# Negated row maxima of an attention kernel: split out of PSUM by ScalarE and VectorE, and a new order of all steps

## What was changed

The maxima are now negated by the reduction itself, and the rounding to a high and a low part moves behind the transpose. TensorE transposes 8 columns of m_tok; ScalarE copies PSUM to the high part (rounded), VectorE subtracts that from PSUM into the low part, and the two parts go out in two transfers on the sync queue. "ng" is left only in layer 1, where it adds nan_col. nmT has one buffer for each lane, where it had one for each lane and half: ScalarE waits until the other half's two transfers have landed. The mask is the first load of ScalarE's queue, all six raw-context transfers are on the sync queue, most GpSimd loads are scheduled behind the first query product, some figures of the scheduler are changed, and ranks and load times come from a new search, so the order of steps differs on every engine.

```diff
-    ("vector", "mx"): 1.15, ("vector", "ng"): 0.43, ...
+    ("vector", "mx"): 1.15, ("vector", "ng"): 0.3, ("vector", "nm"): 0.4, ...
-WIRE_FREE_AT = 7.0
-FREE_AT = {"tensor": 5.4, "vector": 7.0, "scalar": 4.6, "gpsimd": 4.8, "sync": 4.6}
-LANDS = {**{("tensor", ("qp", 0, 0, c)): 5.4 for c in range(PAIRS)},
-         **{("scalar", ("kt", 0, 0, c)): 8.2 if c else 6.8 for c in range(PAIRS)}}
+WIRE_FREE_AT = 8.0
+FREE_AT = {"tensor": 5.5, "vector": 7.2, "scalar": 5.4, "gpsimd": 5.0, "sync": 5.4}
+LANDS = {**{("tensor", ("qp", 0, 0, c)): 5.5 for c in range(PAIRS)},
+         **{("scalar", ("kt", 0, 0, c)): 8.3 if c else 7.2 for c in range(PAIRS)}}
...
-BONUS = {('window', 'tensor'): 0.1, ('window', 'vector'): 0, ...
+BONUS = {('window', 'tensor'): 0.1, ('window', 'vector'): 0.1, ...
...
+        if n not in ("mask1", "xT1", "kraw1", "sides"):
+            first = first + [(T, ("qp", 0, 0, 0))]
...
-                p.add(V, ("ng", l, s, hs), "ng", [(V, ("mx", l, s, hs, t, sp)) for t in range(TT) for sp in range(2)])
-                p.add(T, step, "nm", [(V, ("ng", l, s, hs))], takes=("one", step))
-                p.add(A, step, "nm", [(T, step)], gives=[("one", step)])
-                p.add(Y, step, "dma", [(A, step)], kb=NM_KB)
+                found = [(V, ("mx", l, s, hs, t, sp)) for t in range(TT) for sp in range(2)]
+                if l == 1:
+                    p.add(V, ("ng", l, s, hs), "ng", found)
+                p.add(T, step, "nm", [(V, ("ng", l, s, hs))] if l == 1 else found, takes=("one", step))
+                p.add(A, step, "nm", [(T, step), (Y, ("nm", l, s, 0) if hs else ("nm", l - 1, s, 1))][:2 if l or hs else 1])
+                p.add(V, step, "nm", [(A, step)], gives=[("one", step)])
+                p.add(Y, step, "dma", [(V, step, 0.45)], kb=NM_KB, own=0.55)
...
-        nm_tok = sb("nm_tok", [P, LANES, 2, TT, 16])
-        nmT = sb("nmT", [16, LANES, 2, S], F32R)
+        nmT = sb("nmT", [8, LANES, 2, S], F32R)
...
-                for r in (0, 1):
+                for r in range(R_ROWS):
                     sp.dma_start(*raw_pairs(r, 0, 1)).then_inc(landed["kraw0_first"], 16)
                 sp.wait_ge(raw_cleared, 2)
-                for r in (0, 1):
+                for r in range(R_ROWS):
                     sp.dma_start(*raw_pairs(r, 1, PAIRS)).then_inc(landed["kraw0"], 16)
...
-                        sp.dma_start(q_stack[R_ROWS + PARTS * R_MAX::PARTS * LOW_ROW, s, 4 * hs:4 * hs + 4].bitcast(F32),
-                                     nmT[:, s, hs].bitcast(F32)).then_inc(max_rows[s][hs], 16)
+                        for low in range(2):
+                            if not past("sp", evac(step).sem, evac_count(step, 1 - low)):
+                                sp.wait_ge(evac(step).sem, evac_count(step, 1 - low))
+                            first = R_ROWS + PARTS * R_MAX + PARTS * LOW_ROW * low
+                            sp.dma_start(q_stack[first::HROWS, s, 4 * hs:4 * hs + 4].bitcast(F32),
+                                         nmT[:, s, low].bitcast(F32)).then_inc(max_rows[s][hs], 16)
...
+                act.dma_start(mask0_raw, dram["mask0"].partition_broadcast(MAX_ROWS)).then_inc(landed["mask0"], 16)
+                act.dma_start(xT(0), dram["xT"][0].rearrange("p f t -> p (f t)")).then_inc(landed["xT0"], 16)
                 act.dma_start(col[:], dram["cols"]).then_inc(landed["cols"], 16)
-                act.dma_start(xT(0), dram["xT"][0].rearrange("p f t -> p (f t)")).then_inc(landed["xT0"], 16)
-                act.dma_start(mask0_raw, dram["mask0"].partition_broadcast(MAX_ROWS)).then_inc(landed["mask0"], 16)
-
-                act.wait_ge(raw_cleared, 1)
-                act.dma_start(*raw_pairs(2, 0, 1)).then_inc(landed["kraw0_first"], 16)
-                act.wait_ge(raw_cleared, 2)
-                act.dma_start(*raw_pairs(2, 1, PAIRS)).then_inc(landed["kraw0"], 16)
...
-                        if not past("act", max_rows[s][step[3]], 16 * l):
-                            act.wait_ge(max_rows[s][step[3]], 16 * l)
-                        nc.scalar.activation(nmT[:, s, step[3]], d.rearrange("p a q -> p (a q)")[0:16, 0:S], ACT.Copy
-                                             ).then_inc(ev, 2)
+                        before, sent = max_rows[s][1 - step[3]], 32 * (l + step[3])
+                        if not past("act", before, sent):
+                            act.wait_ge(before, sent)
+                        nc.scalar.activation(nmT[:, s, 0], d.rearrange("p a q -> p (a q)")[0:8, 0:S], ACT.Copy
+                                             ).then_inc(ev, 1)
...
-                        nc.vector.tensor_reduce(found, pair_ps[:, UNIT["pair", step]], AX.X, ALU.max
+                        nc.vector.tensor_reduce(found, pair_ps[:, UNIT["pair", step]], AX.X, ALU.max, negate=True
                                                 ).then_inc(taken(step).sem, 1)
...
-                        if l == 1:
-                            for t in range(TT):
-                                ins = nc.vector.tensor_scalar(high[:, t].bitcast(F32R), found[:, t], -1.0, nan_col[:, t:t + 1],
-                                                              ALU.mult, ALU.add)
-                        else:
-                            ins = nc.vector.tensor_scalar(high.bitcast(F32R), found, -1.0, None, ALU.mult)
-                        ins.then_inc(neg_hi.sem, 1)
-                        dve.wait_ge(neg_hi.sem, neg_hi.after(step))
-                        last = nc.vector.scalar_tensor_tensor(low, found, -1.0, high, ALU.mult, ALU.subtract)
-                        last.then_inc(neg_lo.sem, 1)
+                        for t in range(TT):
+                            found = m_tok[:, s, hs, t]
+                            ins = nc.vector.tensor_scalar(found, found, nan_col[:, t:t + 1], None, ALU.add)
+                        ins.then_inc(nan_added.sem, 1)
+                    elif kind == "nm":
+
+                        if not past("dve", ev, evac_count(step, 1)):
+                            dve.wait_ge(ev, evac_count(step, 1))
+                        nc.vector.tensor_tensor(nmT[:, s, 1], d.rearrange("p a q -> p (a q)")[0:8, 0:S], nmT[:, s, 0].bitcast(F32),
+                                                ALU.subtract).then_inc(ev, 1)
...
-                            mm = nc.tensor.transpose(dd[0:16, P * t:P * t + P], nm_tok[:, s, step[3], t], ident)
+                            mm = nc.tensor.transpose(dd[0:8, P * t:P * t + P], m_tok[:, s, step[3], t], ident)
...
-                            if not past("pe", max_rows[s][g // 2], 16 * (l + 1)):
-                                pe.wait_ge(max_rows[s][g // 2], 16 * (l + 1))
+                            if not past("pe", max_rows[s][g // 2], 32 * (l + 1)):
+                                pe.wait_ge(max_rows[s][g // 2], 32 * (l + 1))
```

More of the change, by code:

```diff
@@ L603, in build @@
         ctx_lo = signal("ctx_lo", "ct", "vector")
-        neg_hi = signal("neg_hi", "ng", "vector")
-        neg_lo = signal("neg_lo", "ng", "vector")
+        nan_added = signal("nan_added", "ng", "vector")
         inverted = signal("inverted", "nz", "vector")
@@ L726, in _ @@
                         hs = step[3]
-                        if not past("sp", evac(step).sem, evac_count(step)):
-                            sp.wait_ge(evac(step).sem, evac_count(step))
-                        sp.dma_start(q_stack[R_ROWS + PARTS * R_MAX::PARTS * LOW_ROW, s, 4 * hs:4 * hs + 4].bitcast(F32),
-                                     nmT[:, s, hs].bitcast(F32)).then_inc(max_rows[s][hs], 16)
+                        for low in range(2):
[4 more added lines that the diff above has]
+                                         nmT[:, s, low].bitcast(F32)).then_inc(max_rows[s][hs], 16)
                     elif kind == "rows":
@@ L1003, in _ @@
                     kind, l, s = step[:3]
-                    if kind in ("turn", "q", "k", "v", "o", "ff2", "qp"):
+                    if kind in ("turn", "q", "k", "v", "o", "ff2", "qp", "nm"):
                         d = product(step)
@@ L1080, in _ @@
                             dve.wait_ge(max_full.sem, max_full.after(step))
+                        if l:
+                            if not past("dve", dense_full.sem, dense_full.after(("nm", l - 1, s, hs))):
+                                dve.wait_ge(dense_full.sem, dense_full.after(("nm", l - 1, s, hs)))
                         found = m_tok[:, s, hs, t].rearrange("p (h a k) -> p h a k", h=HALVES, a=2)[:, :, sp_]
-                        nc.vector.tensor_reduce(found, pair_ps[:, UNIT["pair", step]], AX.X, ALU.max
+                        nc.vector.tensor_reduce(found, pair_ps[:, UNIT["pair", step]], AX.X, ALU.max, negate=True
                                                 ).then_inc(taken(step).sem, 1)
@@ L1089, in _ @@
                             dve.wait_ge(taken(last).sem, taken(last).after(last))
-                        if l:
```

(28 more changed lines are left out.)

2 lines of the change are left out of this document (1 added, 1 removed), and 2 rows, old and new, of the table COST.

## The program it belongs to

```python
# layer 0, query = x, key = value = ctx
scores = jnp.einsum('bqhd,bkhd->bhqk', q, k)
scores = jnp.where(mask == 0, jnp.float32(-1e+20), scores)
attn = jax.nn.softmax(scores / jnp.sqrt(jnp.float32(EMBED)), axis=-1)
out = jnp.einsum('bhqk,bkhd->bqhd', attn, v).reshape(B, S, E)
x = layernorm(out @ w_out + b_out + query, g1, beta1)
x = layernorm(relu(x @ w_ff1 + b_ff1) @ w_ff2 + b_ff2 + x, g2, beta2)
# layers 1 and 2
h = _layernorm(x, ln1_g, ln1_b)
x = x + _mha(h, h, h, ..., tgt_mask)
h = _layernorm(x, ln2_g, ln2_b)
x = x + _mha(h, encoder_outputs, encoder_outputs, ..., None)
h = _layernorm(x, ln3_g, ln3_b)
return x + relu(h @ ff_w1 + ff_b1) @ ff_w2 + ff_b2
```

## Baseline

| what | us |
|---|---|
| time, median of 3 runs (lowest, highest) | 219.66 (217.95, 221.74) |
| the profiled execution's own time | 219.77 |
| its span on the slowest core (core 3) | 218.0 |
| spans of the other cores | 213.4 to 217.3 |
| PE busy (share of the span) | 192.9 (88%) |
| DVE busy | 152.2 (70%) |
| ACT busy | 101.1 (46%) |
| POOL busy | 68.8 (32%) |

### Profiler output for the unedited kernel

The page is one execution under the profiler, slowest core; times in us unless marked ns, Lnnn a source line. Parts: engine busy times, 40 slices in busy tenths (PEclk is TensorE's granted clock), DMA queues, the critical chain, the costliest instruction groups (busy, mean ns, idle before and its releaser), DMA issues.

```text
span 218.0 us, 3915 instructions; the slowest of 8 cores (213.4 to 218.0 us)
## 1 busy us (share of the span) xinstructions
PE 192.9 (88%) x1564; PEld 133.7 (61%) x1564; DVE 152.2 (70%) x291; ACT 101.1 (46%) x162; POOL 68.8 (32%) x91
## 2 busy tenths in 40 slices
PE   7664589889979999979999999998878999999994
PEld 3232234455469999947756667577434555889982
DVE  4769889976885156589979676779999868650101
ACT  2494237499954437211362635813117778151210
POOL 6399437107867485932000003003000004030000
PEclk9999599999999999999999999999999999999999
DMA  6783027032725423272630000324410000000011
GB/s 136 175 292 120 14 51 229 23 119 72 232 96 141 174 60 135 72 289 75 268 147 3 9 4 6 145 65 177 152 51 3 6 5 3 2 0 3 0 48 48
DMA packets 7538, 19.87 MB, mean 91 GB/s; under 512 B 1188, under 2 KB 1580, under 8 KB 7168
## 3 DMA queue, kind: packets, MB, share of 16 engines
q0 software_dynamic: 2592, 11.08, 15.9%
q1 hardware_dynamic: 4536, 8.00, 10.5%
q10 hardware_dynamic: 392, 0.55, 1.2%
HBM read 12.41 MB, written 0.52 MB: 59 GB/s over the span
## 4 chain that ended last, share of the span: by engine, by line
PE 56%; DVE 30%; ACT 5%; issue 3%; POOL 3%; DMA 2%; ACTq 0%; DVEq 0%; POOLq 0%
DVE m_tok L1082 13%; PE one_ps L1193 13%; PE one_ps L1347 12%; PE one_ps L1405 7%; PE pair_ps L1387 7%; PE one_ps L1329 5%; PE pair_ps L1382 5%; ACT probs L977 3%; DVE nm_tok L1104 2%; DMA hid<-in_mask 2%; PE one_ps L1284 2%; PE one_ps L1316 1%; DVE q_stack L1016 1%; DVE hT L1064 1%; PE pair_ps L1199 1%
## 5 line engine op out<-in xcount | busy, mean ns | idle before, releaser
L1082 DVE TENSOR_REDUCE m_tok<-pair_ps 128x4 f32<-128x1024 f32 x48 | 56.6, 1216 | 7.2 <-PE pair_ps L1387 7.1
L977 ACT ACTIVATE probs<-pair_ps 128x1024 f32<-128x1024 f32 x48 | 47.1, 1021 | 26.8 <-PE pair_ps L1387 26.4
L873 POOL TENSOR_TENSOR res<-y,row 128x256 f32<-128x256 f32 x12 | 8.5, 731 | 85.3 <-DVE y L1140 81.9
L1140 DVE TENSOR_TENSOR y<-one_ps,res 128x512 f32<-128x512 f32 x10 | 6.9, 692 | 33.3 <-issue 13.8
L1347 PE MATMUL one_ps<-ff_w,hid 128*128 128x256 f32 x128 | 29.3, 379 | 0.0
L1193 PE MATMUL one_ps<-hT,ff_w 128*128 128x256 f32 x192 | 26.5, 291 | 1.8 <-DVE pv_t L1114 1.2
L1193 PEld LDWEIGHTS one_ps<-hT,ff_w 128*128 128x128 f32 x192 | 24.2, 188 | 3.4 <-DVE hT L1064 1.6
L1387 PE MATMUL pair_ps<-k_stack,q_stack 64*128 64x256 f32 x192 | 23.4, 335 | 3.0 <-POOL k_stack L788 1.8
L1405 PE MATMUL one_ps<-probs,v_ones 128*32 128x256 f32 x384 | 25.3, 384 | 0.7 <-ACT probs L977 0.7
L961 ACT ACTIVATE hid<-one_ps,col 128x256 f32<-128x256 f32 x32 | 13.4, 471 | 26.9 <-PE one_ps L1193 25.4
L1347 PEld LDWEIGHTS one_ps<-ff_w,hid 128*128 128x128 f32 x128 | 23.7, 190 | 2.9
(11 more groups left out here) (115 smaller groups left out, 283.0 us busy)
## 6 DMA issues: line engine op xcount, KB each, us to landing
q_stack<-qT SPq DMA_DIRECT2D x12, 256.0 KB, 2.5
ff_w<-in_ff POOLq DMA_DIRECT2D x4, 512.0 KB, 5.5
ff_w<-in_ff POOLq DMA_DIRECT2D x2, 1024.0 KB, 5.1
ff_w<-in_qkv POOLq DMA_DIRECT2D x2, 768.0 KB, 5.5
k_stack<-kT SPq DMA_DIRECT2D x6, 256.0 KB, 2.6
k_stack<-ctxT SPq DMA_DIRECT2D x6, 256.0 KB, 2.7
row<-in_rows POOLq DMA_DIRECT2D x2, 512.0 KB, 5.9
probs<-in_ctxT POOLq DMA_DIRECT2D x3, 256.0 KB, 3.6
```

The costliest lines, as they stand in the source:

```text
L977: nc.scalar.activation(probs[:, UNIT["probs", key], kt].rearrange("p n s -> p (n s)"), pair_ps[:, UNIT["pair", step]].rearrange("p h k s - ...
L1082: nc.vector.tensor_reduce(found, pair_ps[:, UNIT["pair", step]], AX.X, ALU.max).then_inc(taken(step).sem, 1)
```

## A guess before measuring

VectorE and what it releases were taken to set the pace first in layer 0, TensorE, busy nearly throughout, later. Sum: 219.7 - 3.0 - 0.6 - 1.5 + 0.5 = 215.1 us, range 210.5 to 220.0.

## On the chip

Run time went up by 1.8%.

The changed kernel takes 223.26 us in the median (223.00 to 223.99), beside 220.13 us (217.95 to 221.74) for the kernel before: ratio 1.018, interval 1.010 to 1.027. The ratio compares the fast runs alone, without the kernel before's 221.74 us, so it lies above the quotient of the two medians. The changed kernel is slower; whether by over 2% the interval leaves open.

What follows compares the result with a forecast made beforehand.

Steps and rivals of the forecast that it cites:

- the new order of steps: Changed order on every engine: said to give or take 2 us, for which nothing was counted.
- The negation's stall: Layer 0, first negation's subtraction on VectorE, 4.24 us on the slowest core: its removal was to save 3.0 us.
- Other delays of the negation in layer 0: GpSimd's other delays of the negation in layer 0: their removal was to save 1.5 us.
- The earlier mask: Start: mask issued 0.91 us earlier, raw context on one queue takes some back; a gain of 0.6 us counted.
- The second transfer, and VectorE's exchange of operations: Each of 12 turns: two small VectorE operations become one PSUM read, about even; the later second transfer adds 0.5 us.
- The rival: Layers 1 and 2: single-buffer waits starve TensorE 0.5 us or more a turn; with worse order 224.5 us; slower by over 2% 0.10.

## Review

### Why the prediction was wrong

The kernel was forecast to gain 4.6 us and lost 3.1. The step that failed is the new order of steps, which was said to give or take 2 us and was counted as nothing. The main cause: what the removed negation saves is taken back within layer 0, on the cores that end last, by a stall of the same kind 36 us later, where the new order puts other VectorE operations on SBUF beside a long run of GpSimd's; and layers 1 and 2 become 1.5 and 2.0 us longer, the second for the most part by a fall of TensorE's clock. On the slowest cores, the changed kernel is 5.1 us ahead behind the first lane's attention of layer 0 (47.92 against 53.06 us). It ends layer 0 at the same 90.14 us, and ends 3.5 us later for the other two layers. With GpSimd's three subtractions for layer 1's weights left out of the changed kernel, the new stall was gone, the slowest core's layer 0 took 86.23 us, layer 2 43.78 us on seven of eight cores, and the time fell by 3.3 us to 219.95. That is no gain on the kernel before (ratio 1.006, 0.998 to 1.014): layer 1 stayed at 57.34 us, where it took 55.89 before.

- **The negation's stall is worth 3.0 us.** The size came out near. Before, the four cores where the negation's subtraction took 4.24 us ended layer 0 at 88.5 to 90.1 us (mean 89.1), the other four at 85.6 to 87.1 (mean 86.4): 2.8 us. The comparison is not clean, as three of those other four cores were held later, at the subtraction for the context's low part (two took 3.73 us, where free cores took 1.28); ahead of that, behind the first lane's attention, the four stalled cores were about 4.5 us behind in the mean. And the negation's stall is gone. What failed is that the slowest core would keep this gain. After, seven cores have a stall of over 2 us at that later place: the context's subtraction takes 4.7 us on two, which end layer 0 at 88.5 and 90.1 us, and 2.1 us on one; the product that normalizes the attention takes 3.9 us on four, which end it at 84.8 to 87.3. The core without one ends at 83.35.
- **Other delays of the negation in layer 0 give 1.5 us.** No run measures this term by itself. Before, the first operation of the second negation took 1.23 to 1.36 us on all eight cores, where that of the third and fourth took 0.13 to 0.17. The negations are gone, but the mean over cores of layer 0 fell by only 1.7 us in all (87.74 to 86.07). In the kernel before, with its order and start, leaving out the negation and the low part made that mean 4.25 us shorter (83.49), near the 4.5 us of this term and the stall together; so the saving is real where nothing takes its place. That this kernel's 215.47 us lies near the forecast is luck, as it has neither the new order nor the low part.
- **The earlier mask gives 0.6 us.** The start as a whole came out wrong in sign. The mask did reach VectorE earlier (3.7 to 4.2 us, where it was 4.3 to 5.9), yet the first reduction to maxima starts at 13.4 to 15.4 us, where it started at 11.6 to 13.4. The first keys still wait for the transfers of the mask's rows and of the raw context to land (10.73 us on one core, 9.73 before), and VectorE's first addition to the keys, now beside GpSimd's, takes 1.16 to 3.00 us on seven cores in place of 0.69 to 0.73.
- **The second transfer, and VectorE's exchange of operations, cost 0.5 us.** In the order it was read from, the term was mis-sized by more than ten times. With the order and start of the kernel before and the new negation the kernel took 222.2 us; the same without the low part took 215.47, and its stages were 5.8 us shorter in sum. VectorE's work itself is cheap (0.40 us a turn). What was not priced is the chain: PSUM is held until VectorE comes to it (TensorE waited 0.52 us for that in one row), the second transfer starts behind that, and the single buffer is free only when both have landed (ScalarE waited 2.1 to 3.2 us). No run tells these shares apart. In the new order most of this is hidden: without the low part the changed kernel took 221.98 us, 1.3 less, within the intervals.
- **The new order can give or take, and was counted as nothing.** With no low part in either kernel, the new order and start took 221.98 us and those of the kernel before 215.47, 6.5 us less; layer 0 was 4.2 us longer in the mean, with the new stalls in it. Layer 1 took 1.5 us longer than before, with the low part (57.40) or without it (57.34): by the traces the first exponentials come 2.6 us later, behind the other lane's products. The order alone makes it that long only where there is no low part (57.34 against 55.79); with the low part the old order took 57.02 too, so the two costs overlap and don't add. In layer 2 TensorE's granted clock fell on seven cores (0.64 at 161 to 165 us on core 0); the core where it held took 43.77 us, the others about 45.40, beside 43.40 before. With the old negation the same order took 230.35 us, so it was no neutral term either way.
- **The rival, ScalarE waiting for the single buffer in layers 1 and 2, ending at 224.5 us.** The time came out near it by luck, the way did not. In the changed kernel ScalarE's copy never waited for the other half's transfers, and layer 1 was as long without the second transfer. With the order of the kernel before the wait is there, but in layer 0: 2.1 to 3.2 us on every core.

Left open: why the clock in layer 2 held on core 1 and fell on the others after the same idle 1.32 us, which of the reordered steps makes layer 1 longer, and how the low part's cost divides between PSUM, transfer and buffer.

### What to carry to other kernels

When one stalled instruction leaves the path, look in the trace for the other instructions of that engine which can stall the same way, and at what the new order puts beside them: here the slowest core was simply another one, at the same 90.14 us, and the trace of the kernel before already showed the later subtraction held on five of eight cores (two took 2.38 or 3.73 us, on the others 1.28). Price a step that is moved behind a transpose as a chain, from PSUM through both engines to the landing of the last transfer and the freeing of its buffer, not by the length of its instructions. Time an order and the work it was searched for together, and each alone: here the new negation in the old order gave a ratio of 1.021, the new order with the old negation 1.057, and the whole 1.018.

### What the runs showed of the hardware

A VectorE operation on SBUF was held not by one GpSimd operation but by a whole run of them: 4.71 us beside four operations in a row of 0.70 (half of the 1.40 for two), 1.26 and 1.29 us. On the core where GpSimd paused for 0.20 us behind its first operation, waiting for a transfer, the same subtraction took 2.14 us, and with the three GpSimd subtractions left out at most 0.69. Those held most were a subtraction, a product and a scalar_tensor_tensor whose two tensor inputs lie in SBUF; the new subtraction with one input in PSUM (0.40 us in the mean of 12) was never held. With the old negation in the new order an operation with a single SBUF input, the tensor_scalar, was held as well, for 3.22 us. The Trainium skill, page "SBUF — State Buffer", section "Who interferes with whom", says that a VectorE instruction with two SBUF inputs contends with a GpSimd instruction that reads SBUF, that the shared ports are an exclusive lock, and that the order of issue decides which of the two waits. The trace agrees on these operations being held, and shows one held through several GpSimd instructions (4.71 us against 1.26 to 1.29 for one). Which issued first it does not tell: VectorE's row starts at 55.79 us, ahead of GpSimd's at 56.09, but VectorE's row before it (a transpose, 55.15 + 0.72) ends only at 55.87.

The same program's cores differ in which operation is held: before, four of eight had the 4.24 us stall; after, two had one of 4.7 us, four 3.9, one 2.1, and one none of over 2 us. And one stall can cost more than its length when TensorE runs dry beside it: TensorE was busy for 1.52 of the 4.00 us from 56 us on core 0, and its granted clock was then 0.50, the 1.2 GHz level, at 60 to 66 us. Core 0 was 1.55 us behind core 3 at the first residual sum (47.92 against 46.37) and 6.8 us at the end of layer 0, so it lost 5.2 us between; on core 3 the clock was 1.00, the 2.4 GHz level, at 60 to 66 us.
